# Projection phase: who makes the remainders of the bf16 splits, the query bias and the mask count

## What was changed

- k0 and k1: ScalarE copies each bank twice, as float32 into `rest` and as bf16 into part 0. GpSimd subtracts part 0 from `rest` in place, ScalarE rounds that to part 1, and GpSimd writes the second difference as part 2. The buffers `rest` are single. A bank is free after ScalarE's two copies.
- q0: VectorE subtracts part 0 from the bank (adding the bias) into `rest`, ScalarE rounds it to part 1, VectorE writes part 2.
- All `less` products are gone. The query bias is ScalarE's bias operand; the "live" factor, its four spreading products and its reduction over the mask are gone, and the factor 0.25 is in the square root's scale. Whole zero rows of the mask are covered by the flag `general` instead.
- The four count products per batch become one, over a mask that VectorE adds up over its four tiles first.
- A batch uses 12 PSUM slots in place of 13. Stores have a semaphore for each kind, and the store of q0 of the batch before now follows the loads and the stores of mask and values.

The diff, cut to its core:

```diff
@@ sync
             for b in range(NB):
-                if b > 0:
-                    store_parts(b - 1, "q0")
                 if b + 1 < NB and b > 0:
                     load_ctx(b + 1)
                     load_mask(b + 1)
                     load_x(b + 1)
                 store_mask(b)
                 store_values(b, 0)
+                if b > 0:
+                    store_parts(b - 1, "q0")
                 store_parts(b, "k0")
                 store_values(b, 1)
                 store_parts(b, "k1")
@@ tensor
                 columns(b, "k0", CT[half])
-                if b > 0:
-                    less(b - 1, "q0", 1)
                 values(b, 0, 0)
-                if b > 0:
-                    less(b - 1, "q0", 2)
                 values(b, 0, 1)
-                less(b, "k0", 1)
                 columns(b, "k1", CT[half])
-                less(b, "k0", 2)
                 values(b, 1, 0)
-                less(b, "k1", 1)
-                for t in range(TT):
...
-                    mm = pe.matmul(out(b, 7)[0:PARTS, t * P:(t + 1) * P], spread, const["ident_b"][:, :], start=True, stop=True)
...
-                less(b, "k1", 2)
                 values(b, 1, 1)
-                for t in range(TT):
-                    mm = pe.matmul(count_bank[0:NB, :], pick[...], Z[half][:, t, :], ...)
+                pe.wait_ge(mask_made, mask_summed(b))
+                pe.matmul(count_bank[0:NB, :], pick[...], Z_sum[half][:, :], ...)
                 columns(b, "q0", XT[half])
@@ scalar
+            def take(b, n):
+                if b > 1:
+                    act.wait_ge(parts_stored[n][b % 2], PER_PARTS[n] * (b // 2))
+                if n in by_pool and b > 0:
+                    act.wait_ge(remains[n], third(n, b - 1, 0))
...
+                for m in range(DC):
+                    src = product_bank(b, n, m)
+                    act.wait_ge(made[n], DC * b + m + 1)
+                    for dst in ([rest[n][:, m, :]] if n in by_pool else []) + [part[n][b % 2][:, 0, m, :]]:
+                        ins = nc.scalar.activation(dst, src[:, :], ...)
+                    ins.then_inc(rounded[n], 1)
+            def next_part(b, n):
+                if n not in by_halves:
+                    act.wait_ge(remains[n], rest_made(n, b, 0))
+                    nc.scalar.activation(part[n][b % 2][:, 1, :, :], rest[n][:, :, :], ACT.Copy).then_inc(rounded[n], 1)
+                    return
+                for m in range(DC):
+                    act.wait_ge(remains[n], rest_made(n, b, m))
+                    nc.scalar.activation(part[n][b % 2][:, 1, m, :], rest[n][:, m, :], ACT.Copy).then_inc(rounded[n], 1)
@@ gpsimd
+            def split(b, n):
+                if n in by_pool:
+                    pool.wait_ge(rounded[n], taken(n, b, DC - 1))
+                    nc.gpsimd.tensor_tensor(rest[n][:, :, :], rest[n][:, :, :], part[n][b % 2][:, 0, :, :], ALU.subtract).then_inc(remains[n], 1)
+                pool.wait_ge(rounded[n], second(n, b, pieces(n) - 1))
+                nc.gpsimd.tensor_tensor(part[n][b % 2][:, 2, :, :], rest[n][:, :, :], part[n][b % 2][:, 1, :, :], ALU.subtract).then_inc(remains[n], 1)
...
+            for b in range(NB):
+                split(b, "k0")
+                split(b, "k1")
@@ vector
-                nc.vector.tensor_reduce(none[half][:, :], Z[half][:, :, :], AX.X, ALU.min).then_inc(none_found, 1)
+            def sum_mask(b):
+                nc.vector.tensor_tensor(Z_pairs[:, :, :], Z[half][:, 0:2, :], Z[half][:, 2:4, :], ALU.add).then_inc(mask_made, 1)
+                nc.vector.tensor_tensor(Z_sum[half][:, :], Z_pairs[:, 0, :], Z_pairs[:, 1, :], ALU.add).then_inc(mask_made, 1)
...
+            def rest_of(b, n):
+                for m in range(DC):
+                    dve.wait_ge(rounded[n], taken(n, b, m))
+                    nc.vector.scalar_tensor_tensor(out=rest[n][:, m, :], in0=product_bank(b, n, m)[:, :], scalar=w["b" + n][:, m:m + 1], in1=part[n][b % 2][:, 0, m, :],
+                                                   op0=ALU.add, op1=ALU.subtract).then_inc(remains[n], 1)
+            def third_of(b, n):
+                for m in range(DC):
+                    dve.wait_ge(rounded[n], second(n, b, m))
+                    nc.vector.tensor_tensor(part[n][b % 2][:, 2, m, :], rest[n][:, m, :], part[n][b % 2][:, 1, m, :], ALU.subtract).then_inc(remains[n], 1)
...
                 normalize(b)
+                if b > 0:
+                    third_of(b - 1, "q0")
                 values(b, 1, 0)
...
                     mask_of(b + 1)
                     moments(b + 1)
+                    rest_of(b, "q0")
+                    sum_mask(b + 1)
```

More of the change, by code:

```diff
@@ L84, in project_phase @@
         Z = two("a_masked_q", [P, TT, T], BF16)
-        none = two("a_none", [P, TT], F32)
-        live = two("a_live", [P, TT], BF16)
-        live_rows = two("a_live_rows", [PARTS, T], BF16)
+        Z_pairs = sb("a_masked_pairs", [P, 2, T], BF16)
+        Z_sum = two("a_masked_sum", [P, T], BF16)
         X = two("a_x", [P, TT, D], F32)
@@ L94, in project_phase @@
         part = {n: two(f"a_part_{n}", [P, PARTS, DC, T], BF16) for n in ("k0", "k1", "q0")}
+        rest = {n: sb(f"a_rest_{n}", [P, DC, T], F32) for n in ("k0", "k1", "q0")}
         VA = [two(f"a_va{l}", [P, TT, H, VW], F32) for l in range(2)]
@@ L104, in project_phase @@
         made = {n: sem(f"a_{n}_made") for n in ("k0", "k1", "q0")}
-        split = {n: sem(f"a_{n}_split") for n in ("k0", "k1", "q0")}
+        rounded = {n: sem(f"a_{n}_rounded") for n in ("k0", "k1", "q0")}
+        remains = {n: sem(f"a_{n}_remains") for n in ("k0", "k1", "q0")}
         v_made = [sem(f"a_v{l}_made") for l in range(2)]
         v_out = [sem(f"a_v{l}_out") for l in range(2)]
-        live_made, live_out = sem("a_live_made"), sem("a_live_out")
         x_turned, x_by_act, x_by_dve = sem("a_x_turned"), sem("a_x_by_act"), sem("a_x_by_dve")
@@ L110, in project_phase @@
         counted, summed = sem("a_counted"), sem("a_summed")
-        masked, none_found, live_found = sem("a_masked"), sem("a_none_found"), sem("a_live_found")
+        mask_made = sem("a_mask_made")
         ln_stat, ln_var, ln_std, ln_inv, ln_out = (sem(f"a_ln_{n}") for n in ("stat", "var", "std", "inv", "out"))
         ones_set = sem("a_ones_set")
-        bias_chain = sem("a_bias_chain")
+        bias_scaled = sem("a_bias_scaled")
         tail = sem("a_tail")
         guarded = sem("a_scale_guarded")
-        stored = [sem(f"a_stored{i}") for i in range(2)]
+        keys_stored, queries_stored = ([sem(f"a_{n}_stored{i}") for i in range(2)] for n in ("keys", "queries"))
@@ L118, in project_phase @@
+        parts_stored = {"k0": keys_stored, "k1": keys_stored, "q0": queries_stored}
+        values_stored = [sem(f"a_values_stored{i}") for i in range(2)]
+        mask_stored = [sem(f"a_mask_stored{i}") for i in range(2)]
         dead_stored = sem("a_dead_stored")
-        PER_SPLIT = PARTS * DC
-        PER_STORE = 16 * (3 + 3 * PARTS)
         N_REST = 10
-        def split_count(b, i, m):
-            return PER_SPLIT * b + DC * i + m + 1
+        by_pool, by_halves = ("k0", "k1"), ("q0",)
@@ new lines, in project_phase, with pieces, taken, second @@
+        PER_PARTS = {"k0": 2 * 16 * PARTS, "k1": 2 * 16 * PARTS, "q0": 16 * PARTS}
+        def pieces(n):
+            return DC if n in by_halves else 1
+        def taken(n, b, m):
+            return (DC + pieces(n)) * b + m + 1
+        def second(n, b, m):
+            return (DC + pieces(n)) * b + DC + m + 1
+        def rest_made(n, b, m):
+            return 2 * pieces(n) * b + m + 1
+        def third(n, b, m):
+            return 2 * pieces(n) * b + pieces(n) + m + 1
+        def masked(b):
+            return 3 * b + 1
@@ L128, in project_phase, with mask_paired, mask_summed @@
+        def mask_paired(b):
+            return 3 * b + 2
+        def mask_summed(b):
+            return 3 * b + 3
         block = mem.enter_context(nc.Block())
@@ L208, in _ @@
             for half in range(2):
-                sp.wait_ge(stored[half], PER_STORE * (NB // 2))
+                for n in ("k0", "q0"):
+                    sp.wait_ge(parts_stored[n][half], PER_PARTS[n] * (NB // 2))
+                sp.wait_ge(values_stored[half], 16 * 2 * (NB // 2))
+                sp.wait_ge(mask_stored[half], 16 * (NB // 2))
             sp.wait_ge(dead_stored, 16)
@@ L214, in _, with column_room @@
         def _(pe):
+            def column_room(b, n, m):
+                if n in by_pool:
+                    pe.wait_ge(rounded[n], taken(n, b, m))
+                else:
+                    pe.wait_ge(remains[n], rest_made(n, b, m))
             def room(b, p):
-                b, p = (b, p - 7) if p >= 7 else (b - 1, p + 6)
+                b, p = (b, p - 7) if p >= 7 else (b - 1, p + 5)
                 if b < 0:
@@ L224, in room @@
                 elif p in (4, 5):
-                    pe.wait_ge(split["k1"], split_count(b, 2, p - 4))
```

(127 more changed lines are left out.)

65 lines of the change are left out of this document (21 added, 44 removed).

## What the kernel has to compute

```python
qp = (q @ Wq_w.T + Wq_b).reshape(B, Sq, NUM_HEADS, D_K)      # q = _layernorm(x), layer 0
kp = (k @ Wk_w.T + Wk_b).reshape(B, k.shape[1], NUM_HEADS, D_K)
vp = (v @ Wv_w.T + Wv_b).reshape(B, v.shape[1], NUM_HEADS, D_K)
scores = einsum('bqhd,bkhd->bhqk', qp, kp) / sqrt(D_K)
scores = where(mask[:, None, :, :] == 0, -10000.0, scores)
attn = softmax(scores)
...
kh = (k @ W_k)...; vh = (v @ W_v + b_v)...                   # layer 1, the same ctx
```

## Where the time went without the edit

| | |
|---|---|
| median of 3 executions | 1427.3 us |
| the profiled execution | 1428.33 us |
| its span | 1426.6 us |
| PE busy over the span | 1325.1 us (93%) |
| DVE busy | 953.4 us (67%) |
| ACT busy | 848.7 us (59%) |
| POOL busy | 423.0 us (30%) |
| DMA, mean over the span | 120 GB/s |

### Its profile

One profiled execution on the slowest core, in us unless ns is written; L12 is line 12 of the kernel. 1 busy time (PEld: TensorE's weight loads), 2 busy tenths in 40 slices (PEclk: granted clock), 3 DMA queues, 4 the chain that ended last, 5 costly groups with the idle time before them and its releaser, 6 DMA issues. The chain is left out here.

```text
span 1426.6 us, 21388 instructions
## 1 busy us (share of the span) xinstructions
PE 1325.1 (93%) x7436; PEld 649.5 (46%) x7436; DVE 953.4 (67%) x1683; ACT 848.7 (59%) x1489; POOL 423.0 (30%) x639
## 2 busy tenths in 40 slices
PE   7999979999999999999999999999998999960798
PEld 4555532333443434434455545554544444420487
DVE  5444428888788887887666688888753335997532
ACT  3545433767777677777755655565563446859432
POOL 0000000024434444345465433333330002549300
PEclk9999986999999999999999999999999999985899
DMA  8677767323242333423323553343110001416132
GB/s 300 230 284 244 270 186 174 101 77 113 61 136 75 108 100 102 136 76 90 114 87 114 153 166 101 99 121 97 58 32 15 0 0 45 171 50 265 46 103 88
DMA packets 87915, 170.75 MB, mean 120 GB/s; under 512 B 14585, under 2 KB 49156, under 8 KB 86276
## 3 DMA queue, kind: packets, MB, share of 16 engines
q1 hardware_dynamic: 87038, 167.70, 36.8%
q10 hardware_dynamic: 774, 1.72, 0.6%
HBM read 108.27 MB, written 60.31 MB: 118 GB/s over the span
## 5 line engine op out<-in xcount | busy, mean ns | idle before, releaser
L1236 DVE TENSOR_REDUCE b_neg_max<-b_score 128x1 f32<-128x512 f32 (+3 forms) x864 | 541.3, 663 | 184.1 <-PE b_score L785 93.5
L1009 ACT ACTIVATE b_probs<-b_exp 128x512 f32<-128x512 f32 (+1 forms) x864 | 463.5, 581 | 282.3 <-PE b_exp L807 281.7
L782 PE MATMUL b_score<-b_k_stack,b_q_stack 97*128 97x512 bf16 (+3 forms) x1024 | 357.1, 352 | 15.3 <-DMA b_k_stack<-s_one 9.4
L807 PE MATMUL b_exp<-b_q_stack,b_k_stack 100*128 100x512 bf16 (+3 forms) x1024 | 345.6, 343 | 6.4 <-ACT b_probs L1009 5.6
L828 PE MATMUL b_av<-b_probs,b_values 128*17 128x512 f32 (+3 forms) x2048 | 229.4, 520 | 3.6 <-POOL b_probs L1107 3.4
L782 PEld LDWEIGHTS b_score<-b_k_stack,b_q_stack 97*128 97x128 bf16 x1024 | 100.0, 98 | 252.3 <-DVE b_neg_max L1236 128.1
L1115 POOL CAST b_max_parts<-b_neg_max 128x16 bf16<-128x16 f32 x64 | 12.8, 201 | 481.5 <-DVE b_neg_max L1236 479.1
L807 PEld LDWEIGHTS b_exp<-b_q_stack,b_k_stack 100*128 100x128 bf16 x1024 | 100.2, 99 | 82.8 <-ACT b_probs L1009 25.0
L1107 POOL TENSOR_SCALAR_AFFINE_SELECT b_probs<-b_probs 128x512 f32<-128x512 f32 x96 | 61.4, 641 | 177.0 <-ACT b_probs L1009 176.5
L785 PE MATMUL b_score<-diag_qk,minus_big 128*128 128x128 bf16 x512 | 113.0, 221 | 0.0
L1663 POOL TENSOR_TENSOR f_hidden<-f_tmp,f_hidden 128x2048 int32<-128x2048 int32 x8 | 44.3, 5531 | 138.4 <-DVE f_tmp L1615 138.4
(11 more groups left out here) (219 smaller groups left out, 1795.8 us busy)
## 6 DMA issues: line engine op xcount, KB each, us to landing
b_q_stack<-s_q SPq DMA_DIRECT2D x384, 64.0 KB
s_k<-a_part_k SPq DMA_DIRECT2D x48, 256.0 KB, 5.7
b_k_stack<-s_k SPq DMA_DIRECT2D x60, 192.0 KB
s_up<-f_up SPq DMA_DIRECT2D x6, 1536.0 KB, 5.1
s_va<-a_va SPq DMA_DIRECT2D x16, 544.0 KB, 5.1
b_values<-s_va SPq DMA_DIRECT2D x16, 544.0 KB, 4.3
a_mask_q<-mask_in SPq DMA_DIRECT2D x8, 1024.0 KB, 7.8
out_dram<-normed SPq DMA_DIRECT2D x16, 512.0 KB, 3.0
```

Source lines behind the costliest of these rows:

```text
L782: mm = pe.matmul(o, q, KS[half][0:R_MAX, h, 0:w], start=True, stop=causal or not general)
L807: mm = pe.matmul(o, k, QS[half][0:NSTACK, h, q0:T], start=True, stop=not masked)
L1009: nc.scalar.activation(probs[kc][:, h0:h0 + m, q0:T], exp_bank[n % RINGS][:, 0:m * w].rearrange("p (h n) -> p h n", h=m), ACT.Exp).then_in ...
L1236: nc.vector.tensor_reduce(neg_max[u][:, qt, h0:h0 + m], score_bank[n % RINGS][:, 0:m * w].rearrange("p (h n) -> p h n", h=m), AX.X, ALU.ma ...
```

## Forecast, written ahead of the run

TensorE was taken to set the projection phase's pace: 2.6, 0.7 and about 0.9 us, together 4.3 us a batch, 34 us over eight, less 4 us for DMA and the phase's end, about 30 us gained: 1397 us, range 1386 to 1411.

## Measured

Change in run time: -2.6%.

The kernel after takes 1389.76 us (median of four executions, 1389.36 to 1390.42) against 1426.94 us before (1426.56 to 1428.52). The ratio is 0.9739, 95% interval 0.9725 to 0.9753: 37.2 us faster. The profiled execution took 1389.82 us with a span of 1388.1 us.

What follows compares the result with a forecast made beforehand.

Steps and rivals of the forecast that it cites:

- The pace: Projection phase: TensorE is busy for all 40 us from 140 to 180 us; the change removes only TensorE work from that path.
- The size of a batch's gain: Projection phase: 4.3 us less a batch, 34 us over eight, leaving a batch of 19 us.
- The subtracting products: TensorE's order in a batch: a pair takes 0.44 us and six pairs go, 2.6 us.
- the counts: TensorE's order in a batch: four count products take 0.96 us and three of the four go, 0.7 us.
- The term for the bias and the spreading products: TensorE's order in a batch: two bias and four small spreading products are worth about 0.9 us more.
- DMA and the end of the phase: Projection phase: some transfers come late at a share near 0.88, and its end gets a little longer; 4 us off for both.
- The other engines: Beside TensorE's path, a batch: GpSimd's four differences take 9.5 us of 19, VectorE and ScalarE 11 to 12 us each.
- The way in which the kernel could have become slower: Projection phase: GpSimd's differences at over 6 us become the pace, 24 us or more a batch, near 1434 us; slower 0.04.
- the range: Whole kernel: 1397 us predicted, 8 times in 10 between 1386 and 1411 us.

## Looking back

### Why the prediction was right, and where it was off

**The pace.** The prediction was that TensorE's order of products alone sets the time of a batch, so that whatever leaves it is gained in full. That held, and it is the main cause of the result: with its products fewer, a batch fell from 23.32 to 18.59 us with TensorE busy 40 of 40 us in both. With twelve bf16 products a batch put back in the kernel after, as many as the subtracting products of before but with their output overwritten and nothing to wait for, the kernel took 1409.62 us, 19.9 us more, and the batch 2.50 us more: six pairs of 0.43 or 0.44 us, less 0.1 us in the query block. So more than half of the gain is the plain length of the subtracting products. It is not the time of the round trips between TensorE and ScalarE, which stay absent with these products back, and for which TensorE had waited 0.6 us in the whole phase before. With only the four count products cut to one, the kernel before took 1420.01 us and lost 0.65 us a batch, their spacing. The bias and spreading products were not tried alone; their share is read from the spacing.

**The size of a batch's gain.** The prediction had 4.3 us a batch, 34 us in all; it was 4.73 us, 36.0 us up to the last batch's query products. The subtracting products (2.6 forecast, 2.69 found) and the counts (0.7 and 0.65) were right. The term for the bias and the spreading products was mis-sized. It had 0.9 us, and their own spacing is indeed 0.95 us (0.31 for the spreading products, and 0.32 for each of two bias products, which is what two blocks of query products of 1.91 us leave of 4.46 us). What it left out is that the products beside them get shorter too: the eight query products from 3.82 to 3.54 us, the key block behind them from 3.53 to 3.43 us, the transposes from 0.94 to 0.88 us. These 0.44 us are what the sum of 4.3 us lacked. The bf16 type alone does not make them: behind the full 128*128 bf16 products that were put back, four float32 products took 1.72 us, no more than without. All the longer blocks stand beside a product of another shape (3*128, 128*3 or 128*8 in the rows, against 128*128), and the values ahead of the count product, which stayed, still take 1.82 us against 1.72 us elsewhere. That the shape is the cause fits these rows, but no run varied it alone.

**DMA and the end of the phase.** The prediction took 4 us off because DMA would run at a share near 0.88 and come late, and because the last parts pass two engines. This step failed. The share was even higher, 0.93 at 332 GB/s, but TensorE waited for no load or store between the first weights and the end of the phase. With 0.79 MB more stored in each batch the share read 1.03 at 376 GB/s and the batch was still 18.59 us. The buffers are double, and the transfers land well within a batch: the median time from issue to landing was 9.2 us for the slowest kind, the mask's store, and the context of the next batch, whose load was issued at 105.06 us and takes 4.9 us (median), is first read at 122.16 us. The end did not get longer either: from the start of the phase's last query block to the first score product it took 20.1 us (155.80 to 175.91) against 20.4 us (191.75 to 212.19), and the last store was issued 6.7 us after that start (162.48) against 7.4 us (199.10). Passing the last query parts through ScalarE and VectorE in turn took no longer than the subtractions on TensorE had.

**The other engines.** The prediction had GpSimd at 9.5 us a batch, from an instruction of two float32 operands at 2367 ns; it was 9.8 us. That they agree so well is in part luck: about half of the differences take 2.13 us, the others 2.7 or 3.2 us. VectorE was forecast at 11 to 12 us and came to about 13 us (28 to 29 us in 40), mostly because its layer norm instruction doubled to 834 ns beside GpSimd. It cost nothing, as VectorE still waited 36.5 us for values. ScalarE, forecast at 11 to 12 us too, came to 9.8 us (21.2 us in 40). The way in which the kernel could have become slower, GpSimd's differences at over 6 us each, was far off: they took 2.4 to 2.5 us in the mean and 3.2 us at most. With the keys' remainders moved from GpSimd to VectorE the kernel took 1394.41 us, so most of the gain does not depend on which of the two has them.

**The time outside the phase.** The prediction had no term for it. Between the two profiled executions it makes 2.2 us, between the medians about 0.9 us. In both kernels TensorE idles between the phases (for 9.4 us before, 11.5 us after), the granted clock falls to 0.50, its level of 1.2 GHz, while it idles, and it works at that level for the first part of the attention phase. Stretches of the kernel before and of the kernel after, in this order:

```profile
212.00:240.00 28.00, 27.66 (x64) 6.07 (x64) 24.63 (x40) 7.16 (x11) 1.67 (x8) 0.50 0.80 182
240.00:241.00 1.00, 1.00 (x7) 0.31 (x4) 0.10 (x1) 0.00 (x0) 0.00 (x0) 0.73 0.24 66
1090.00:1110.00 20.00, 17.41 (x59) 8.60 (x58) 6.34 (x14) 9.05 (x12) 0.00 (x0) 0.91 0.00 1
```

```profile
176.00:200.00 24.00, 23.84 (x49) 5.11 (x49) 22.90 (x38) 4.86 (x7) 1.68 (x8) 0.50 0.82 188
200.00:201.00 1.00, 1.00 (x8) 0.58 (x8) 0.45 (x2) 0.92 (x2) 0.00 (x0) 0.81 0.53 135
1050.00:1070.00 20.00, 16.65 (x64) 8.18 (x63) 6.96 (x17) 8.82 (x12) 1.25 (x2) 1.00 0.04 12
```

Before, the clock rises 28.3 us after the first score product, and it drops once more near 1090 us (0.91 over 20 us); after, it rises 24.5 us after the first score product and does not drop. The work from there to the first product of the gated feed-forward phase took 885.0 us after and 887.2 us before. Of the 2.2 us, 1.6 us lie before the second drop (878.9 us against 880.5 us up to the transposes ahead of that phase) and 0.6 us at it (6.1 us against 6.7 us from there). Other runs agree: with the clock rising after 24.3 and 24.8 us the same way took 884.7 and 884.9 us, and 889.3 us where it rose only after 31.6 us. With the keys' remainders on VectorE it rose after 22.8 us but dropped a second time, and the way took 885.4 us. So the later the clock rises, the longer the same work takes. That the change itself makes the clock rise earlier is not shown, and it may be no more than where the start of the phase falls: in the run with extra stores, where the projection phase is as short as in the kernel after, it rose latest of all.

**The sum.** The gain was 37.2 us where about 30 was forecast. The 7.2 us between them are the 4 us taken off for DMA and the end of the phase, 2.0 us of a batch's gain that was put too low, 0.3 us at the end of the phase and about 0.9 us outside it. The mechanism was as forecast, and the measured time lies near the fast end of the range because most of the sizes missed to the same side.

### What to carry to other kernels

Where one engine is busy for every microsecond of a stretch, cost a change by the spacing of starts in its order of work, including what the neighbours of a removed instruction gain (0.44 of 4.73 us here). An instruction on an engine beside it may take twice its time and cost nothing. Look for waits before taking time off for DMA: a share of 0.93 with double buffers cost nothing here, and 13 per cent more bytes did not either. Products that exist only to split a number are better made as differences on an engine with idle time. Which one mattered little here (4.7 of 37.2 us), and what it did cost fits VectorE coming late to the one copy that TensorE needed next.

### What the runs showed of the hardware

GpSimd and VectorE shut each other out in some pairs of instructions. Timeline of the kernel after, two places with both engines at once, and the four layer norm instructions of the second (min, median, max ns):

```profile
100.50 1.22 DVE L419 TENSOR_SCALAR a_masked_q<-a_mask_q 128x2048 bf16<-128x2048 int32 x1
100.54 3.17 POOL L388 TENSOR_TENSOR a_part_k<-a_rest_k,a_part_k 128x1024 bf16<-128x1024 f32 x1 [1.17 <-ACT a_part_k L357]
111.54 3.23 DVE L450 TENSOR_SCALAR a_xn<-a_x,a_mv,a_rstd 128x256 f32<-128x256 f32 x4
111.85 2.13 POOL L388 TENSOR_TENSOR a_part_k<-a_rest_k,a_part_k 128x1024 bf16<-128x1024 f32 x1 [1.17 <-ACT a_part_k L357]
```

```profile
L450 DVE TENSOR_SCALAR a_xn<-a_x,a_mv,a_rstd x4: 401/408/2257, 111.5 to 114.4; 128x256 f32<-128x256 f32 x4
```

Three of the four take about 408 ns, and one takes 2257 ns, a little more than GpSimd's 2.13 us instruction that started beside it: it was held for the whole of it, not slowed in part. With GpSimd idle the mean is 409 ns. It goes the other way round too: the GpSimd instruction that started 0.04 us after VectorE's mask instruction (1.22 us) took 3.17 us in place of 2.13 us. The values' additions, which read a bank, keep a mean of 689 ns. The Trainium skill, "SBUF — State Buffer", section "Who interferes with whom", says that a VectorE instruction in a two-port mode and a GpSimd instruction exclude each other for the whole instruction, whichever came first. This trace agrees that the second waits for all of the first (2257 ns against 408 ns, 3.17 us against 2.13 us); in which mode VectorE ran, it does not show.

DMA moved 376 GB/s over 40 us, loads and stores mixed, in the run with extra stores, while the share read 1.03. The Trainium skill, "DMA: Bandwidth & Descriptors", section "Bandwidth", gives 425 GB/s for a 16 MB load while the pair's other core is idle and about 358 GB/s for each core when both stream. This trace agrees with the first in that one active core went past 358 GB/s; no run here had two cores streaming.
